# Softmax numerators in f32 without halves, and one load of expert offsets per routed pass

**Profile.** One profiled execution on the slowest core, in us unless ns is written; L12 is line 12 of the kernel. 1 busy time (PEld: TensorE's weight loads), 2 busy tenths in 40 slices (PEclk: granted clock), 3 DMA queues, 4 the chain that ended last, 5 costly groups with the idle time before them and its releaser, 6 DMA issues.

```text
span 933.6 us, 20697 instructions
## 1 busy us (share of the span) xinstructions
PE 839.5 (90%) x6872; PEld 549.7 (59%) x6872; DVE 713.9 (76%) x1437; ACT 470.8 (50%) x884; POOL 415.7 (45%) x419
## 2 busy tenths in 40 slices
PE   1887899999569999887889999999998999999997
PEld 1466656777335777656665666654565455666664
DVE  5887547888978988736877888877988888875554
ACT  2867553788525787535776432354333543333332
POOL 3832288333776344488323852323542225422222
PEclk9999999999769999999999999999999999999999
DMA  8978546341222323938895431111111111121112
GB/s 298 371 186 194 140 139 140 107 113 58 67 84 83 70 69 92 307 111 168 198 253 182 124 91 64 65 46 53 50 46 59 47 54 41 60 65 69 68 68 68
DMA packets 123267, 106.62 MB, mean 114 GB/s; under 512 B 75672, under 2 KB 97944, under 8 KB 123168
## 3 DMA queue, kind: packets, MB, share of 16 engines
q1 hardware_dynamic: 117024, 88.51, 33.3%
q0 software_dynamic: 6144, 16.79, 6.1%
HBM read 58.98 MB, written 30.02 MB: 95 GB/s over the span
## 4 chain that ended last, share of the span: by engine, by line
PE 61%; issue 4%; DVE 2%; POOL 2%; ACT 1%; DMA 1%; POOLq 0%; DVEq 0%; ACTq 0%
PE ps L1058 28%; PE ps L1105 13%; PE ps L1033 6%; PE ps L1087 3%; PE ps L1249 2%; POOL xs_dram L748 1%; PE ps L1280 1%; PE ps L1124 1%; PE ps L1073 1%; PE ps L1172 1%; PE ps L1269 1%; PE ps L1259 1%; PE ps L1211 1%; PE ps L1206 1%; POOL hh L720 1%
## 5 line engine op out<-in xcount | busy, mean ns | idle before, releaser
L720 POOL TENSOR_TENSOR hh<-hid,hh 128x512 f16<-128x512 f32 x120 | 145.0, 1210 | 253.6 <-ACT hh L827 250.6
L1319 DVE SCALAR_TENSOR_TENSOR hid<-gtanh,ps 128x512 f32<-128x512 f32 (+2 forms) x184 | 114.6, 623 | 122.4 <-ACT gtanh L806 106.6
L806 ACT ACTIVATE gtanh<-ps 128x512 f32<-128x512 f32 (+2 forms) x184 | 100.4, 546 | 201.1 <-PE ps L1058 171.1
L1058 PE MATMUL ps<-xhi,whi 128*128 128x512 f16 x480 | 184.7, 385 | 12.4 <-DVE wlo L1382 5.7
L1058 PE MATMUL ps<-xlo,whi 128*128 128x512 f16 x480 | 184.7, 385 | 0.0
L1058 PE MATMUL ps<-xhi,wlo 128*128 128x512 f16 x480 | 184.5, 384 | 0.0
L1105 PE MATMUL ps<-whi,hh 128*128 128x256 f16 x960 | 174.5, 273 | 5.5 <-POOL hh L720 5.5
L1033 PE MATMUL ps<-whi,xs_sb 128*128 x992 | 127.4, 241 | 34.7 <-issue 21.4
L1333 DVE SCALAR_TENSOR_TENSOR hid<-hid,ps 128x512 f32<-128x512 f32 (+2 forms) x184 | 114.3, 621 | 31.5 <-PE ps L1058 18.6
L1105 PE MATMUL ps<-wlo,hh 128*128 128x256 f16 x480 | 130.8, 273 | 0.0
L827 ACT ACTIVATE hh<-hid 128x512 f16<-128x512 f32 x120 | 75.2, 627 | 106.9 <-DVE hid L1325 72.4
(11 more groups left out here) (205 smaller groups left out, 1495.7 us busy)
## 6 DMA issues: line engine op xcount, KB each, us to landing
ys_dram<-y_sb SPq DMA_DIRECT2D x60, 256.0 KB, 2.5
xs_sb<-c_dram SPq DMA_DIRECT2D x64, 192.0 KB, 2.7
scr<-w_in SPq DMA_DIRECT2D x28, 384.0 KB, 5.4
scr<-we_in SPq DMA_DIRECT2D x32, 304.0 KB, 4.6
xs_sb<-c_dram SPq DMA_DIRECT2D x64, 128.0 KB, 2.9
xs_sb<-c_dram SPq DMA_DIRECT2D x64, 64.0 KB, 2.7
xs_dram<-y_sb SPq DMA_DIRECT2D x1, 3968.0 KB, 14.9
scr<-ws_in SPq DMA_DIRECT2D x8, 384.0 KB, 7.1
```

Source lines behind the costliest of these rows:

```text
L720: pool.tensor_tensor(hlo[:, k, :], hid[:, k % 2, :], hhi[:, k, :], ALU.subtract).then_inc(lo_done, 1)
L806: act.activation(gtanh[:, n % 2, 0:w], ps[:, G_BANK, 0:w], ACT.Tanh, scale=0.5 / W_SCALE)\
L1058: mm = pe.matmul(ps[:, bank, :], w[:, off:off + P], a[:, kc, t0:t0 + HN], start=(i == 0), stop=(i == 3 * KC - 1))
L1319: dve.scalar_tensor_tensor(out=hid[:, k, 0:w], in0=gtanh[:, k, 0:w], scalar=1.0, in1=ps[:, G_BANK, 0:w], op0=ALU.add, op1=ALU.mult).then_i ...
```

**Timings so far.**

| what | before |
|---|---|
| median time (3 runs) | 932.78 us |
| profiled execution, its time and its span | 935.47 us, 933.6 us |
| TensorE matmul busy (PE) | 839.5 us, 90% |
| VectorE busy (DVE) | 713.9 us, 76% |
| ScalarE busy (ACT) | 470.8 us, 50% |
| GpSimd busy (POOL) | 415.7 us, 45% |
| chain that ended last: PE, issue | 61%, 4% of the span |
| mean granted TensorE clock | 0.982 |

**Task.**

```python
# attention: 16 heads of 16, q, k and v normalised per head
scores = jnp.einsum('bhqd,bhkd->bhqk', q, k) * tau[0]
p = jax.nn.softmax(jnp.where(causal, scores, -jnp.inf), axis=-1)
out = jnp.einsum('bhqk,bhkd->bhqd', p, v)
...
# routed experts: 16 experts of width 176, 4 per token, plus a shared expert
def step(acc, ew):
    w_gu, w_d, cw = ew
    h = _silu_mul(x @ w_gu.T, I)
    return (acc + h @ w_d.T * cw[:, None], None)
```

**Change tried.** The softmax numerators `prob` and the values are no longer split: each value product takes f32 numerators as the stationary operand and f32 values (17 columns: 16 and a one) as the moving one, one product where there were two, and the sum of the two halves after it is gone. For the routed experts, the 31 offsets of a pass are loaded into 31 registers at once, in a step of its own placed between the gate and the up matmuls of the unit before the pass; the addresses of gate, up and down are formed ahead of the waits of that step instead of between matmuls. The order strings of all engines are new as well (left out here).

```diff
@@ -90,6 +90,8 @@
             put("SP", "l", "load_xs", u)
             put("SP", "y", "store_y", u)
         put("POOL", "l", "lo", u)
+        if u + 1 in [UNIT[r] for r in RT_PASSES]:
+            put("PE", "g", "experts", [UNIT[r] for r in RT_PASSES].index(u + 1))
         put("PE", "g", "up", u)
         put("ACT", "m", "hi", u)
         put("DVE", "m", "h", u)
@@ -157,8 +159,6 @@
         put("ACT", "T", "q_copy", t)
         put("DVE", "T", "k_copy", t)
         put("DVE", "V", "v_scale", t)
-        put("ACT", "V", "v_hi", t)
-        put("DVE", "U", "v_lo", t)
 
     def attn(h):
         t0 = 4 * h
@@ -175,10 +175,6 @@
             for j in range(2):
                 put("PE", "s", "scores", 2 * n + j)
                 put("ACT", "E", "p_exp", 2 * n + j)
-            put("ACT", "H", "p_hi", n)
-            put("POOL", "P", "p_lo", n)
-            put("DVE", "H", "p_hi", n)
-            put("DVE", "P", "p_lo", n)
             put("PE", "v", "pv", n)
             if n % 2:
                 put("DVE", "o", "o_copy", n // 2)
...
@@ -415,23 +407,20 @@
             return scr[:, at[0] - n32:at[0]]
 
 
-        VW = 2 * (HD + 1)
+        VW = HD + 1
         raw0 = carve(4 * 3 * D)
         raw = [raw0[:, 3 * D * t:3 * D * (t + 1)] for t in range(4)]
         osum = scr[:, 0:2 * HEADS * VW].rearrange("p (t h c) -> p t h c", t=2, c=VW)
-        onum = raw[2][:, 0:2 * HEADS * (HD + 1)].rearrange("p (t h c) -> p t h c", t=2, c=HD + 1)
         q4 = carve(512).bitcast(F16).rearrange("p (h s d) -> p h s d", s=4, d=HD)
         k4 = carve(512).bitcast(F16).rearrange("p (h s d) -> p h s d", s=4, d=HD)
         q4f = q4.rearrange("p h s d -> p (h s d)")
         k4f = k4.rearrange("p h s d -> p (h s d)")
         q4T = carve(2 * 8 * T // 2).bitcast(F16).rearrange("p (b r n) -> p b r n", b=2, n=T)
         k4T = carve(2 * 8 * T // 2).bitcast(F16).rearrange("p (b r n) -> p b r n", b=2, n=T)
-        vaug = carve(4 * HEADS * VW // 2).bitcast(F16).rearrange("p (t h c) -> p t h c", t=4, c=VW)
+        vaug = carve(4 * HEADS * VW).rearrange("p (t h c) -> p t h c", t=4, c=VW)
         prob = carve(2 * 768)
         squares = prob[:, 0:768]
         prob = prob.rearrange("p (b h c) -> p b h c", b=2, h=2)
-        phi = carve(768).bitcast(F16).rearrange("p (b h c) -> p b h c", b=2, h=2)
-        plo = carve(768).bitcast(F16).rearrange("p (b h c) -> p b h c", b=2, h=2)
         ss = sb("ss", [P, 4, 48])
         newton = sb("newton", [P, 3, 96])
         rnorm = sb("rnorm", [P, 2, 96])
...
@@ -935,16 +914,10 @@
                         act.wait_ge(ss_done, 4 * (n // 32) + 4)
                     if m >= 2:
 
-                        act.wait_ge(p_los[j], m - 1)
+                        act.wait_ge(pv_done, m - 1)
 
                     act.activation(prob[:, m % 2, j, :], ps[:, S0 + j, 0:T + P], ACT.Exp, bias=ntau[:, :])\
                         .then_inc(p_exped, 1)
-                elif name == "p_hi":
-                    act.wait_ge(p_exped, 2 * n + 1)
-                    if n >= 2:
-
-                        act.wait_ge(pv_done, n - 1)
-                    act.activation(phi[:, n % 2, 0, :], prob[:, n % 2, 0, :], ACT.Copy).then_inc(p_his[0], 1)
                 elif name == "x_pad":
                     act.wait_ge(proj_ready, n + 1)
                     if n >= 2:
@@ -994,8 +967,8 @@
             pe.wait_ge(consts_loaded, 64)
             pe.wait_ge(act_consts, 2)
             pe.wait_ge(pool_consts, 4)
-            at_expert = [pe.alloc_register(f"at_expert{k}") for k in range(2 * REGS)]
-            offset = [None] * (2 * REGS)
+            at_expert = [pe.alloc_register(f"at_expert{k}") for k in range(NBLK)]
+            offset = {}
 
             def wait_shared(j):
                 pe.wait_ge(*w_split(j))
@@ -1008,31 +981,35 @@
                 if name in ("gate", "up") and PASSES[WHERE[n][0]][0] == RT:
                     r, c = WHERE[n]
                     _, s, h = PASSES[r]
-                    k, slot = 2 * (n % REGS), 2 * (c % XRING)
+                    slot = 2 * (c % XRING)
                     if name == "gate":
-                        if c == 0:
-                            pe.wait_ge(eoff_ready, q_of(h, s) + 1)
-
-                        pe.wait_ge(down_done, n - REGS + 1)
                         for j in range(xs_loads(c)):
-                            pe.reg_load(at_expert[k + j], eoff[0:1, h, 2 * c + j:2 * c + j + 1])
-                            offset[k + j] = pe.snap(at_expert[k + j], min_val=(2 * c + j) // (HN // P) * EW,
-                                                        max_val=(E0 - 1) * EW)
+                            offset[n, j] = pe.snap(at_expert[2 * c + j], min_val=(2 * c + j) // (HN // P) * EW,
+                                                   max_val=(E0 - 1) * EW)
+                    part = 0 if name == "gate" else I0
+
+                    def weights(j, kc, w):
+                        return w[:, ds(offset[n, j] + (EXP0 + kc * 2 * I0 + part), I0)]
+
+                    for j in range(xs_loads(c)):
+                        for kc in range(KC):
+                            pe.lower_ap(weights(j, kc, whi))
+                            pe.lower_ap(weights(j, kc, wlo))
+                    if name == "gate":
                         if r == RT_PASSES[0] and c < E0:
                             wait_expert(min(2 * c + 1, E0 - 1))
                         pe.wait_ge(act_done, n)
                         pe.wait_ge(xs_loaded[c % XRING], 16 * xs_count(r, c))
-                        bank, part, done = G_BANK, 0, gate_ready
+                        bank, done = G_BANK, gate_ready
                     else:
                         pe.wait_ge(h_ready, n)
-                        bank, part, done = U_BANK, I0, up_ready
+                        bank, done = U_BANK, up_ready
                     for j in range(xs_loads(c)):
                         i = 0
                         for kc in range(KC):
                             for w, a in ((whi, 0), (whi, KC), (wlo, 0)):
                                 mm = pe.matmul(ps[:, bank, j * I0:(j + 1) * I0], xs_sb[:, slot + j, a + kc, :],
-                                               w[:, ds(offset[k + j] + (EXP0 + kc * 2 * I0 + part), I0)],
-                                               start=(i == 0), stop=(i == 3 * KC - 1))
+                                               weights(j, kc, w), start=(i == 0), stop=(i == 3 * KC - 1))
                                 i += 1
                     mm.then_inc(done, 1)
                 elif name in ("gate", "up"):
@@ -1059,6 +1036,9 @@
                                            start=(i == 0), stop=(i == 3 * KC - 1))
                             i += 1
                     mm.then_inc(done, 1)
+                elif name == "experts":
+                    pe.wait_ge(eoff_ready, n + 1)
+                    pe.load(at_expert, eoff[0:1, n % 2, :])
                 elif name == "turn":
                     r, c = WHERE[n]
                     m = BLOCK[r] + c
@@ -1075,6 +1055,14 @@
                 elif name == "down" and PASSES[WHERE[n][0]][0] == RT:
                     r, c = WHERE[n]
                     m, k = BLOCK[r] + c, n % 4
+
+                    def weights(b, w, wide, at):
+                        return w[0:wide, ds(offset[n, b] + (EXP0 + 2 * KC * I0 + at), D)]
+
+                    for b in range(xs_loads(c)):
+                        for wide, at in ((IA, 0), (P, D)):
+                            pe.lower_ap(weights(b, whi, wide, at))
+                            pe.lower_ap(weights(b, wlo, wide, at))
                     pe.wait_ge(hT_done, m + 1)
                     if c == 0:
                         pe.wait_ge(*acc_emptied(r))
@@ -1085,7 +1073,7 @@
                                                                  (2, whi, P, D), (2, wlo, P, D))):
                             at_h = P * (3 * b + part)
                             mm = pe.matmul(ps[:, Y_BANK + m % 2, D * b:D * b + D], hh[0:wide, k, at_h:at_h + P],
-                                           w[0:wide, ds(offset[2 * (n % REGS) + b] + (EXP0 + 2 * KC * I0 + at), D)],
+                                           weights(b, w, wide, at),
                                            start=(i == 0), stop=(i == 4))
                     mm.then_inc(down_done, 1)
                 elif name == "down":
@@ -1212,9 +1200,8 @@
                                        start=False, stop=True, skip_group_check=True)
                     mm.then_inc(s_ready, 1)
                 elif name == "pv":
-                    pe.wait_ge(p_los[0], n + 1)
-                    pe.wait_ge(p_los[1], n + 1)
-                    pe.wait_ge(v_los, n // 8 * 2 + 2)
+                    pe.wait_ge(p_exped, 2 * n + 2)
+                    pe.wait_ge(v_scaled, n // 8 * 2 + 2)
                     if n == 0:
                         pe.wait_ge(placed, 2)
                     if n == 16:
@@ -1227,11 +1214,10 @@
                         head = 2 * (n % 8) + j
```

(54 more changed lines are left out.)

**Predicted.** The prediction took TensorE, busy for 90% of the span, to bound the kernel. It summed -17 us (register loads), -10 us (waits for VectorE) and +6 us (f32 value matmuls) to -21 us, or 912 us, between 896 and 930 us.

**Outcome.** The kernel now needs 4.0% more time.

The changed kernel takes 971.99 us (median of 9 runs, 966.1 to 974.56), against 934.3 us for the kernel before in the same comparison (10 runs, 932.25 to 935.65): a ratio of 1.0397, 95% interval 1.0377 to 1.0418, or 38 us slower. The profiled execution took 964.33 us, its span is 962.5 us.

A forecast was written before the change was run, and what follows sets the result against it.

The forecast's parts named there:

- 17 us won at the register loads: Ahead of the routed gate and up matmuls: one load per pass takes most of TensorE's 21.4 us of issue waits, -17 us.
- 10 us won from waits for VectorE: Layer norm transposes (15.4 us of waits) and hidden units (9.4 us): dropping the high and low halves gives -10 us.
- 6 us lost to f32 products: Value matmuls in attention: six f32 ones replace twelve f16 ones per head pair, +0.2 us per pair, +6 us in all.
- a matmul costs about 110 ns: f32 value matmuls: if the extra weight-load time adds to the spacing, each takes about 110 ns and six take 0.66 us.
- 38 + 72 = 110 ns: Value matmuls: f16 spacing of 38 ns plus 72 ns extra for an f32 weight load (169 against 97 ns).
- The strongest way to the slower side: f32 value matmuls may not overlap, 323 ns each: +47 us over 32 pairs, about 953 us; chance of slower 0.12.
- 953 us: Whole kernel, if f32 value matmuls do not overlap: +47 us over 32 pairs, with -27 us of wins.
- 27 us of wins: Wins kept in the slower case: -17 us at the register loads and -10 us from waits for VectorE.

**Why the prediction was wrong.**

The prediction was 912 us (896 to 930): 17 us won at the register loads, 10 us won from waits for VectorE, 6 us lost to f32 products. The kernel took 972 us.

**The main cause is the f32 value products, which hold TensorE three times as long in stretches where TensorE sets the pace.** A pair took 0.46 us as twelve f16 products and takes 1.46 us as six f32 ones at full clock, so 32 pairs cost 32 us more. With the f32 products alone put into the kernel before, it took 965.8 us in place of 934.2, which is 31.6 us. With everything of the change kept and only the element type set to f16 (low halves left out), it took 923.2 us, 49 us less than the changed kernel. What TensorE's time is worth there was measured as well: with each f16 product issued nine times in place of once, a pair took 1.20 us longer, 38 us over 32 pairs, and the kernel 36 us longer (959.3 against 923.2). That 32 and 31.6 us agree so closely is in part luck: in the trace of the kernel with the f32 products alone, pairs at the lower clock bring the growth of the value products to 37.3 us (14.5 to 51.8 us busy), and some 6 us came back elsewhere.

**The term that was mis-sized is "a matmul costs about 110 ns".** A record does cost about that: the weight loads of twelve records, 1.42 us in all and 0.19 us each, stand (1.42 - 0.19) / 11 = 112 ns apart. That the prediction's 38 + 72 = 110 ns is so near is luck: its 38 ns was 0.46 us divided by twelve, with the tail of the last product in it, where f16 products follow each other in about 25 ns, and the f32 weight load that it took from a transpose (169 ns) measured 192 ns here (median). But an f32 product is two records, so it costs 224 ns and six cost 1.34 us and the tail of the last, not 0.66 us. The loss was +32 us at full clock where +6 us was written, and in the new order some 44 us in all (the 48.8 us between 923.2 and 972.0, less 5 us by which a pair of six f16 products is shorter than one of twelve). The trace before held the fact: the 8 f32 products that spread the time steps of the state-space layer had 16 records.

```profile
L1269 PE MATMUL ps<-scr 8*128 8x512 f32 x16 | 9.0, 640 | 0.0
```

The prediction had taken f32 transposes for its model, which have one record each (96 of them, x96). The strongest way to the slower side that it named, f32 products that do not overlap, was the right fear with the wrong mechanism: 243 ns per product as two records, not 323. Its 953 us was too low even so: it still counted on 27 us of wins. On the Trainium skill, page "TensorE: Matmul & The Clock Gate", section "LDWEIGHTS (loading the stationary operand)", a weight load takes its columns divided by 1.2 in ns; an estimate from that page is 107 ns for 128 columns, near the 112 ns of an f32 record here. That holds at the 2.4 GHz level alone: at 1.2 GHz the weight loads stand (2.68 - 0.34) / 11 = 213 ns apart. The same page of the Trainium skill, section "Weight-path perf modes — Fast Weight Load (FWL) and DoubleRow", leaves f32 out of fast weight loads, and the trace agrees: f16 records of this shape follow each other in 25 ns, f32 ones in 112 ns.

**The clock was not in the sum.** At the lower level the twelve f32 records take 2.69 us. To part this from mere occupation, each f16 product was issued nine times, which fills 1.50 us per pair at full clock: that kernel took 959.3 us. Of the 49 us between the kernel with each f16 product issued once (923.2) and the changed kernel (972.0), TensorE's time at full clock thus makes 36 us, and 12.7 us come on top with f32. The clock falls in both kernels, though TensorE had no gap ahead of the fall, but 54 f16 products lose 0.14 us to it and the f32 ones 1.23 us. Between the two profiled executions (964.3 and 959.2 us) the difference is only 5.1 us, and slow pairs account for as much: five in the changed kernel (three at 2.69 us, one at 2.54, and one at 262.6 us that takes 2.58) lose 5.9 us, and the slow ones of the nine-fold kernel 0.8 us. The other 7.6 us are what the changed kernel's median lies above its profiled execution, the fastest of eleven. These run from 964.3 us at a mean clock of 0.966 to 974.6 us at 0.950, but none of the longer ones was traced: that these 7.6 us are the clock as well is likely, not shown.

**The register step was to give 17 us and gave 3.7 us** (930.45 against 934.2 with that part alone; 95% interval of the ratio 0.9944 to 0.999). The waits it aimed at did vanish, 21.4 us in 32 pieces. What came in their place is one load of 31 registers per pass, which holds up TensorE's instruction stream; the prediction had left 4 of the 21.4 us for all that remains. Two of the four loads are short (2.6 and 2.8 us) and no wait shows at them; two take 7.3 and 7.4 us, and TensorE stands still for 4.6 and 5.4 us of these, 10.1 us in all. Most of the rest went into waits for the engine that was now last: TensorE's turns waited 7.4 us for GpSimd's low halves, after 1.2 us before.

**The 10 us from waits for VectorE did not come.** TensorE waited 15.4 us ahead of the layer norm's transposes before and 13.2 us after; for the hidden units it waited 9.4 us ahead of the routed matmuls before and 1.3 us after, but 13.5 us ahead of the shared expert's and the dense ones, where it had been 5.1 us. With the f32 cost out (923.2 us) the change is 11 us faster than before. By subtraction, 3.7 us of that are the register step and 7 us the rest, of which 5 us are TensorE's own saving, (0.46 - 0.30) us for 32 pairs. So 54.5 us of work taken from VectorE bought some 2 us by this sum; no run takes this work away by itself.

**What stays open.** Both parts of the change in the old order and with four numerator buffers took 962.8 us, 9 us less than the changed kernel. Whether the new order or the two buffers make this difference was not tried. Most of it goes with the mean granted clock: four of that kernel's six executions at 0.965 took 958.6 to 963.5 us, and the changed kernel's only one at 0.966 took 964.3 us; two of the six at 0.951 and 0.955 took 969.5 and 972.1 us, and five of the changed kernel's eleven at 0.950 to 0.954 took 972.0 to 974.6 us. Why the changed kernel has the lower mean clock more often is open. So is why a load of the same 31 registers takes 2.6 to 2.8 us in two passes and 7.4 us in the other two.

**What to carry to other kernels.**

When operations are taken from other engines by moving work to TensorE, price the TensorE side by records, not by products: compare a group's count in the trace with the number of calls in the program, and multiply by the spacing of records in a run of them. In a stretch where TensorE is busy throughout, 1 us of it is nearly 1 us of the kernel, while tens of us taken from engines that are not last may buy nothing. A batched register load need not get cheap by batching: two of four loads of 31 registers took 7.4 us in one piece, some two thirds of it open on the engine that can least afford it, where the single loads, two ahead of each of 64 units, had shown only 32 waits of at most 1.2 us. Look at the loads one by one: a median of 5.1 us hid that the other two took 2.6 to 2.8 us and left 1.4 us open between them.

**What the hardware showed that was not expected.**

- An f32 product with 128 stationary columns and 17 moving ones is two records, 243 ns together (1.46 us for six) at the 2.4 GHz level and 448 ns (2.69 us for six) at 1.2 GHz. An f16 product of the same shape follows the one before in 25 ns and hardly minds the clock: 54 of them took 1.50 us at a granted clock of 1.00 and 1.64 us at 0.50.
- The granted clock fell to one half in stretches where TensorE had a record in flight at every moment (0.51 from 251.3 to 262 us of the changed kernel), with narrow products in f32 and, issued nine times each, in f16. In the kernel before it fell at about 243.8 us, within 2.16 us in which TensorE had no record, and stood at 0.50 from 250 to 260 us, where TensorE was busy for 1.37 of 10 us.
- A load of 31 registers from SBUF took 2.6 to 2.8 us on TensorE's queue where it read the first row of the offsets and 7.3 to 7.4 us where it read the second, in every kernel with such loads; single ones took 0.30 us (median).
